# Joining cross-attention and the selective scan into one block, with the scan of tile 0 begun in the last attention step

## The chip, the cores and the metric

The program runs on the 8 NeuronCores of one Trainium2 chip. Each core takes 4 of the 32 sequences (64 tokens each, so 256 tokens) through the whole layer, and the cores exchange nothing. A core has TensorE (matmuls, results go to PSUM), VectorE, ScalarE, GpSimd (which has no access to PSUM) and a sync engine that issues most DMAs. The metric is the device time of the slowest core in microseconds (us).

## The reference, cut to what matters

Three residual branches follow one another, each on a layer norm of its input:

```python
x = x + xattn(layernorm(x), ctx)      # 16 heads of 128, 4 kv groups, rms-normed and rotated q and k, causal
x = x + scan(layernorm(x))            # the part that the change moves
h = layernorm(x)
x = x + ffn(h)                        # h plus self-attention, then a mixture of 16 experts
```

The scan has 256 channels and 16 states. A low-rank projection gives `dt_low` (128 wide), `B` and `C` (16 each); then

```python
dt = softplus(dt_low @ dt_proj.T + bias)
h[t] = exp(dt[t] * A) * h[t-1] + dt[t] * B[t] * x[t]     # A = -exp(A_log); for every channel and state
y[t] = sum over states of h[t] * C[t]  +  D * x[t]
```

## The kernel before, in words

The 256 tokens of a core are two tiles of 128 (two sequences each). The kernel is four functions, each a block of its own: `cross_attention`, `selective_scan`, `self_attention`, `mixture_of_experts`. A block holds one program per engine, written out by hand; engines meet at semaphores only, each engine runs its program in order, and at the end of a block all five meet.

**Cross-attention** runs eight steps, one for each pair of kv group g and tile t, in the order of `XA_ORDER` (L274): (0,0), (1,0), (0,1), (1,1), (2,0), (3,0), (2,1), (3,1). `run(s)` exists once per engine (ScalarE L445, VectorE L578, TensorE L802). In step s the softmax of step s is finished (`exps`, `normalise`, `p_turn`), its transposed probabilities are copied from bank T to `PT[0]` by ScalarE (L457) and to `PT[1]` by VectorE (L593), `values` multiplies them, the result is split into a high part by ScalarE (L469) and a low part by VectorE (L603), and 12 matmuls add it to `ACC[:, t]`. In between, the projections of step s+2 and the scores of step s+1 are made. GpSimd computes norms and scales (`norms`, L671).

Matrix products are taken in three passes over a high and a low part of each operand, so every weight piece that lands is rounded by ScalarE (`w.round`, L110) and its remainder is taken by VectorE or GpSimd (`w.rest`, L115). `XA_SPLITS` (L279) says which pieces are split in which step: the first list by ScalarE and VectorE in the middle of the step, the second by ScalarE and GpSimd at its end. `SA_SPLITS` and `ME_SPLITS` do the same for later stages. Pieces come in the order of `XA_PIECES` through 12 slots; the sync engine reloads a slot when its piece has been used.

**ScanInputs** (L159) prepares one tile for the scan: `moments`, `deviation` (GpSimd), `normalise`, `turn` (transpose), `keep`, `project`, `low_rank`, `split` (B and C into three bf16 parts), `expand`, `magnitude`, `exponential`, `logarithm`, `positive`, and `step_sizes`, which gives `dt` and `u = dt * x`. Tile 0 (`first`) is prepared in the last two steps of cross-attention; tile 1 (`second`) within the scan block.

**The scan** takes 16 batches q of four states for one half of the channels: batches 0 to 7 are tile 0, 8 to 15 tile 1. A batch needs: `spread_b` and `spread_c` (TensorE, 4 matmuls each, repeat the rows of B and C over the partitions), the decays (ScalarE, four exponentials, L947), the input `bx` (B times u: on VectorE from PSUM at L975, every third batch on GpSimd at L1025 from a copy that ScalarE made at L937), the scan (VectorE `tensor_tensor_scan`, L996), the read-out `cy` (VectorE, L983), a sum of four states to two (GpSimd, L1036), and `add_up` (TensorE, two matmuls that add into `Y`, L1069). At the end of the block VectorE adds `Y` to `X` (L1011).

Of the kernel before, what the change touches and what calls it, by code (L numbers as in the profile page):

```python
# [22 lines left out]
P = 128  # L23
# [6 lines left out]
HD = 128  # L30
# [253 lines left out]
def cross_attention(nc, X, xd, d, w, tables, first):  # L284
# [6 lines left out]
    with ExitStack() as ctx:  # L291
# [40 lines left out]
        scan_banks = [J[j_use[n][0]] for n in ("scan0", "scan1")]  # L332
        t_names = [("q", 0), ("k", 0)]
# [27 lines left out]
        def _(sp):  # L361
# [15 lines left out]
            for j in range(SLOTS, 2 * SLOTS - 1):  # L377
# [9 lines left out]
        def _(act):  # L387
# [56 lines left out]
            def run(s):  # L444
# [28 lines left out]
                if s == TILE0_LAST + 1:  # L473
                    first.keep(act, scan_banks[0])
# [399 lines left out]

# [837 lines left out]
```

## Time and profile before

| | us |
|---|---|
| median of 3 runs (lowest to highest) | 315.12 (313.81 to 315.62) |
| the profiled execution | 314.69 |
| its span, slowest core (the others: 308.1 to 312.6) | 312.9 |

The profile shows one execution on the slowest core, core 2. The span is the time from its first to its last instruction; 1.8 us of the execution lie around it. By the timeline the stages are: up to the first step of cross-attention 32.2 us, the eight steps to 122.2, the scan block to 168.8, self-attention to about 245.6, and the experts to the end. Busy shares of the whole span are PE 85%, VectorE 62%, ScalarE 56%, GpSimd 53%. In the timeline an instruction's start is followed by its duration, and an idle time before it stands in brackets with what ended it; the duration of a matmul contains its pipeline, so the distance from one start to the next tells more than the duration.

### The profile page before, as it was taken

How to read it: one execution, taken by the hardware profiler on the slowest of the kernel's cores; microseconds unless marked ns; L12 is line 12 of the kernel's file. 1: busy time of each engine (PE TensorE's matmuls, PEld its weight loads, DVE VectorE, ACT ScalarE, POOL GpSimd, SP SyncE). 2: the span in 40 equal slices, each digit the busy share in tenths (PEclk: the TensorE clock that was granted, in tenths of full speed). 3: DMA queues.
4: the chain of work that ended last, by engine and by line, in shares of the span. 5: the costliest groups of instructions: out<-in, count | busy, mean ns of one | idle time of the engine just before them, and what ended most of it. 6: DMA issues, size and time to landing. Idle time of an engine off the chain costs nothing. (4 is left out here: it accounts for less than half of the span.)

```text
span 312.9 us, 5574 instructions; the slowest of 8 cores (308.1 to 312.9 us)
## 1 busy us (share of the span) xinstructions
PE 265.2 (85%) x1922; PEld 243.1 (78%) x1922; DVE 193.7 (62%) x429; ACT 175.3 (56%) x542; POOL 166.5 (53%) x186
## 2 busy tenths in 40 slices
PE   4639797989999696776876899999998699999995
PEld 4429686878888585564655799999998699999994
DVE  2567767767767537997996444444445345767672
ACT  2363967867867675855520255555555256666631
POOL 3077676977876531456553057777665205443432
PEclk9756999999999899695557999999999999999999
DMA  6997452341233012000000020333333406654001
GB/s 155 269 319 256 81 168 69 108 154 62 68 134 104 32 69 69 1 2 0 0 0 2 0 69 2 137 117 103 101 101 103 153 0 161 194 160 145 2 0 36
DMA packets 11708, 28.98 MB, mean 93 GB/s; under 512 B 2368, under 2 KB 4672, under 8 KB 11456
## 3 DMA queue, kind: packets, MB, share of 16 engines
q1 hardware_dynamic: 10848, 26.16, 26.6%
q0 software_dynamic: 688, 2.39, 3.1%
q8 instruction: 16, 0.26, 0.4%
q14 instruction: 12, 0.10, 0.1%
q10 hardware_dynamic: 144, 0.07, 0.1%
HBM read 29.13 MB, written 0.26 MB: 94 GB/s over the span
## 5 line engine op out<-in xcount | busy, mean ns | idle before, releaser
L110 ACT ACTIVATE w_high<-w_raw 128x1024 fp32r<-128x1024 f32 (+1 forms) x53 | 50.2, 951 | 6.3 <-DMA w_raw<-w_attn_dram 6.3
L115 POOL TENSOR_TENSOR w_low<-w_raw,w_high 128x1024 fp32r<-128x1024 f32 (+1 forms) x22 | 49.1, 2232 | 7.6 <-ACT w_high L110 6.7
L115 DVE TENSOR_TENSOR w_low<-w_raw,w_high 128x768 fp32r<-128x768 f32 (+1 forms) x31 | 38.8, 1255 | 7.4 <-ACT w_high L110 7.4
L1546 POOL TENSOR_TENSOR me_HH<-me_hw,me_HH 128x256 fp32r<-128x256 f32 x25 | 22.2, 886 | 37.8 <-ACT me_HH L1448 37.7
L126 PE MATMUL xa_J<-w_high,xa_XT 128*128 128x512 f32 (+1 forms) x64 | 21.7, 390 | 7.6 <-DVE w_low L115 2.9
L126 PE MATMUL sa_J<-sa_HT,w_high 128*128 128x256 f32 x128 | 24.9, 292 | 0.9 <-DVE sa_HT L1241 0.9
L1285 POOL TENSOR_TENSOR sa_PR<-sa_PR,sa_rinv 128x256 f32<-128x256 f32 x16 | 9.8, 615 | 27.6 <-DVE sa_rinv L1218 27.6
L947 ACT ACTIVATE ss_decay<-si_dt,A 128x126 f32<-128x126 f32 x64 | 19.6, 391 | 7.5 <-POOL si_dt L263 4.7
L1069 PE MATMUL ss_Y<-ident,ss_cs 128*128 128x128 f32 x64 | 17.2, 425 | 7.2 <-POOL ss_cs L1036 7.2
L1036 POOL TENSOR_TENSOR ss_cs<-ss_cy 128x256 f32<-128x256 f32 x14 | 14.4, 1030 | 16.2 <-DVE ss_cy L983 16.2
L996 DVE TENSOR_TENSOR_SCAN ss_state<-ss_decay,ss_bx 128x512 f32<-128x512 f32 x16 | 21.7, 1354 | 2.1 <-POOL ss_bx L1025 2.1
L126 PE MATMUL me_ACC<-w_high,me_HH 128*128 128x256 f32 x100 | 22.4, 287 | 0.2
L1069 PEld LDWEIGHTS ss_Y<-ident,ss_cs 128*128 128x128 f32 x64 | 13.5, 300 | 10.1 <-POOL ss_cs L1036 10.0
L1448 ACT ACTIVATE me_HH<-me_hw 128x256 fp32r<-128x256 f32 x25 | 10.5, 419 | 18.7 <-DVE me_hw L1513 18.3
L126 PEld LDWEIGHTS sa_J<-sa_HT,w_high 128*128 128x128 f32 x128 | 19.8, 191 | 1.1 <-DVE sa_HT L1241 1.1
L126 PEld LDWEIGHTS xa_J<-w_high,xa_XT 128*128 128x128 f32 x64 | 12.5, 205 | 9.9 <-DVE xa_XT L518 3.2
L1175 ACT ACTIVATE sa_PR<-sa_S,sa_nmax 128x128 f32<-128x128 f32 x32 | 11.5, 365 | 14.1 <-DVE sa_nmax L1213 14.1
L126 PE MATMUL me_G<-me_HT,w_high 128*128 128x256 f32 x100 | 19.0, 284 | 0.4 <-issue 0.4
L398 ACT ACTIVATE xa_sq<-xa_J 128x128 f32<-128x128 f32 x56 | 14.8, 294 | 7.6 <-DVE xa_t L529 5.1
L126 PE MATMUL me_U<-me_HT,w_high 128*128 128x256 f32 x100 | 18.9, 282 | 0.0
L1513 DVE TENSOR_TENSOR me_hw<-me_C,me_hu 128x256 f32<-128x256 f32 x22 | 9.3, 425 | 15.1 <-PE me_C L1575 15.0
L126 PE MATMUL sa_J<-sa_HT,w_low 128*128 128x256 f32 x64 | 18.2, 284 | 0.0
(240 smaller groups left out, 879.7 us busy)
## 6 DMA issues: line engine op xcount, KB each, us to landing
w_raw<-w_attn_dram SPq DMA_DIRECT2D x28, 512.0 KB, 4.5
w_raw<-w_moe_dram SPq DMA_DIRECT2D x25, 384.0 KB, 3.5
sel_e<-sel_e_dram POOLq DMA_DIRECT2D x1, 1408.0 KB, 6.4
sel_bc<-sel_bc_dram POOLq DMA_DIRECT2D x1, 768.0 KB, 9.2
xa_ctx_raw<-ctxT_dram SPq DMA_DIRECT2D x2, 256.0 KB, 9.6
X<-x_dram SPq DMA_DIRECT2D x2, 128.0 KB, 6.9
out_dram<-X SPq DMA_DIRECT2D x1, 256.0 KB, 2.2
w_x<-xproj_dram SPq DMA_DIRECT2D x1, 160.0 KB, 12.6
```

What stands on the lines that cost most here:

```text
L110: act.activation(self.part(HI, j), self.raw(j), ACT.Copy).then_inc(self.rounded, 1)
L115: engine.tensor_tensor(self.part(LO, j), self.raw(j), self.part(HI, j), ALU.subtract).then_inc(self.ready(j)[0], 1)
L126: last = pe.matmul(out, lhs(a), rhs(b), start=start and (a, b) == THREE[0], stop=stop and (a, b) == THREE[-1], **kw)
L398: return act.activation(sq[:, head, :], src, ACT.Square, scale=HD ** -0.5, accum_out=ss[s % 2][:, head, :])
L947: last = act.activation(decay[q % DECAY_RING][:, m, :, 1:], inputs[t].dt[:, half, :].rearrange("p (b l) -> p b l", l=LEN)[:, :, 1:], ACT.E ...
L996: dve.tensor_tensor_scan(state[q % RING][:].rearrange("p m t -> p (m t)"), decay[q % DECAY_RING][:].rearrange("p m b l -> p (m b l)"), bx[ ...
L1036: pool.tensor_tensor(cs[q % RING][:], cy[q % RING][:, 0:2, :], cy[q % RING][:, 2:4, :], ALU.add).then_inc(cs_full, 1)
L1069: mm = pe.matmul(Y[:, t, half, :], cs[q % RING][:, m, :], ident[:], start=False, stop=q % PER_HALF == PER_HALF - 1 and m == 1, skip_group_ ...
L1175: last = act.activation(PR[h % 2][:, t, :], S[h % 2][:, t * P:(t + 1) * P], ACT.Exp, bias=nmax[h % 2][:, t:t + 1], accum_out=rsum[h % 2][: ...
L1285: pool.tensor_tensor(PR[h % 2][:], PR[h % 2][:], rinv[h % 2][:, :, None].broadcast_to([P, NT, P]), ALU.mult).then_inc(pr_full, 1)
L1448: act.activation(HH[i % 2][:, HI], hw[i % 2][:], ACT.Copy).then_inc(hh_hi, 1)
L1546: pool.tensor_tensor(HH[i % 2][:, LO], hw[i % 2][:], HH[i % 2][:, HI], ALU.subtract).then_inc(hh_full, 1)
```

## The change

- `XA_ORDER` becomes (0,0), (1,0), (0,1), (2,0), (3,0), (1,1), (2,1), (3,1): tile 0 has its last step at s=4 instead of s=5, so its residual is taken in step 5 instead of 6. `XA_SPLITS` is rewritten to suit: one piece (18) leaves cross-attention, `SA_SPLITS` starts at 18 instead of 19, and one more piece is split among the experts.
- `selective_scan` is gone as a block. Its work is a class `Scan` whose parts are called from the programs of the cross-attention block, now `cross_attention_and_scan`. Batches 0 and 1 of the scan stand inside step 7, batches 2 to 15 behind it, and tile 1's preparation stands among batches 2 to 8.
- Every `bx` is now made on GpSimd from a copy by ScalarE (before: 5 of 16). The sum of four states to two is gone; `add_up` has four matmuls instead of two. The decay ring has 4 buffers instead of 5, `state` and `cy` 2 instead of 3, B's banks are 2 instead of 3.
- The scan's banks are those of the projections and scores (`J`, `S`, and `T` for tile 1's preparation), its sums go into `ACC` itself, and the residual goes to a new tile `X1`.

```diff
-XA_ORDER = [(g, t) for pair in range(0, NG, 2) for t in range(NT) for g in (pair, pair + 1)]
+XA_ORDER = [(0, 0), (1, 0), (0, 1), (2, 0), (3, 0), (1, 1), (2, 1), (3, 1)]
+SCAN_STEP = XA_STEPS - 1
-XA_SPLITS = [([4], [5]), ([6, 7], [8]), ([9], [10]), ([11], [12]), ([13], [14]), ([15], [16]), ([17], [18]), ([], [])]
-SA_SPLITS = {h: 19 + h for h in range(HEADS - 1)}
+XA_SPLITS = [([4, 5], [6]), ([7, 8], [9]), ([], [10]), ([11], [12]), ([13], [14]), ([15], [16]), ([17], []), ([], [])]
+SA_SPLITS = {h: 18 + h for h in range(HEADS - 1)}
...
 # ScalarE, run(s)
-                if s == TILE0_LAST + 2:
+                if s == SCAN_STEP - 1:
                     first.low_rank(act, scan_banks[1])
+                    act.activation(tables["A"][:], tables["alog"][:], ACT.Exp).then_inc(tables["a_exp"], 1)
+                if s == SCAN_STEP:
+                    scan.decays(act, 0)
                 bank, n = t_use["p", s, 0]
...
-                if s == TILE0_LAST + 2:
+                if s == SCAN_STEP - 1:
                     first.magnitude(act, scan_banks[0])
-                    first.exponential(act)
+                if s == SCAN_STEP:
+                    scan.b_copy(act, 1)
+                    scan.decays(act, 1)
                 act.wait_ge(pv_done[1], s + 1)
...
+                if s == SCAN_STEP - 1:
+                    scan.b_copy(act, 0)
+                    first.exponential(act)
+                    first.logarithm(act)
...
+            for q in range(2, Q):
+                scan.b_copy(act, q)
+                if q == 7:
+                    second.magnitude(act, T[0])
+                    second.exponential(act)
+                    second.logarithm(act)
+                scan.decays(act, q)
+                if q == 4:
+                    second.keep(act, T[0])
+                if q == 5:
+                    second.low_rank(act, T[1])
...
 # VectorE
+                if s == SCAN_STEP:
+                    scan.states(dve, 0)          # ahead of the copy to PT[1]
...
+                if s == SCAN_STEP:
+                    scan.states(dve, 1)          # ahead of the low part of OT
+                    scan.read_out(dve, 0)
...
+            for q in range(2, Q):
+                scan.states(dve, q)
+                scan.read_out(dve, q - 1)
+                if q == 2:
+                    residual(1, XA_STEPS)
+                    second.moments(dve)
+                if q == 3:
+                    second.normalise(dve)
+                if q == 5:
+                    second.split(dve, T[1])
+                if q == 6:
+                    second.positive(dve, T[0])
+            scan.read_out(dve, Q - 1)
+            dve.wait_ge(scan.y_full, Q)
+            dve.tensor_tensor(X[:], ACC[:], X[:], ALU.add)
...
 # GpSimd, behind the eight steps
+            first.step_sizes(pool)
+            second.constants(pool)
+            for q in range(Q):
+                if q == 5:
+                    second.deviation(pool)
+                if q == PER_TILE:
+                    second.step_sizes(pool)
+                scan.input(pool, q)
...
 # TensorE
+                if s == SCAN_STEP:
+                    scan.spread_c(pe, 0)
+                    pe.wait_ge(exp_full[0], 2 * XA_STEPS)
+                    scan.spread_b(pe, 1)
                 p_turn(s, 0)
...
+                if s == SCAN_STEP:
+                    pe.wait_ge(exp_full[1], 2 * XA_STEPS)
+                    scan.spread_c(pe, 1)
+                    scan.spread_b(pe, 2)
                 values(s, 0)
...
+                if s == SCAN_STEP - 1:
+                    scan.skip(pe, 0)
+                    scan.spread_b(pe, 0)
+                if s == SCAN_STEP:
+                    scan.turn_over(pe, 1)        # ahead of the 12 matmuls into ACC
...
+            pe.wait_ge(x_full, NT)
+            for q in range(2, Q):
+                scan.turn_over(pe, q)
+                if q == 3:
+                    second.turn(pe, T[0])
+                if q == 4:
+                    second.project(pe, T[1])
+                if q == 5:
+                    second.expand(pe, T[0])
+                    scan.skip(pe, 1)
+            scan.add_up(pe, Q - 1)
...
+    def b_copy(self, act, q):
+        act.wait_ge(self.bb_full, q + 1)
+        if q >= 2:
+            act.wait_ge(self.bx_full, q - 1)
+        act.activation(self.b_all[q % 2][:], self.BB[q % 2], ACT.Copy).then_inc(self.b_full, 1)
+
+    def states(self, dve, q):
+        dve.wait_ge(self.decay_full, q + 1)
+        dve.wait_ge(self.bx_full, q + 1)
+        if q >= 2:
+            dve.wait_ge(self.cy_full, q - 1)
+        dve.tensor_tensor_scan(...).then_inc(self.state_full, 1)
+
+    def input(self, pool, q):
...
+        pool.wait_ge(self.b_full, q + 1)
+        if q >= self.BX_RING:
+            pool.wait_ge(self.state_full, q - self.BX_RING + 1)
+        pool.tensor_tensor(self.bx[q % self.BX_RING][:], self.b_all[q % 2][:], ..., ALU.mult).then_inc(self.bx_full, 1)
+
+    def turn_over(self, pe, q):
+        if q + 2 < Q:
+            self.spread_b(pe, q + 2)             # waits for the copy of batch q
+        if q + 1 < Q:
+            self.spread_c(pe, q + 1)             # waits for the read-out of batch q - 1
+        self.add_up(pe, q - 1)                   # 4 matmuls, fp32
```

The lines that begin with ` #` and the comments at the end of lines are not in the code; they say where a piece stands.

## Rows read from the trace of the kernel before

**Rows 1.** The page, part 2: granted TensorE clock, tenths, 40 slices of 7.8 us.

```profile
PEclk9756999999999899695557999999999999999999
```

**Rows 2.** Timeline, ScalarE: start us, us, engine, line; first exponentials of steps 1, 2, 3, 6, 7.

```profile
43.43 0.42 ACT L431 ACTIVATE xa_PR<-xa_S,xa_nmax 128x192 f32<-128x192 f32 x1 [0.88 <-DVE xa_nmax L565]
...
56.37 0.42 ACT L431 ACTIVATE xa_PR<-xa_S,xa_nmax 128x192 f32<-128x192 f32 x1 [0.89 <-DVE xa_nmax L565]
...
68.20 0.42 ACT L431 ACTIVATE xa_PR<-xa_S,xa_nmax 128x192 f32<-128x192 f32 x1 [0.88 <-DVE xa_nmax L565]
...
101.92 0.42 ACT L431 ACTIVATE xa_PR<-xa_S,xa_nmax 128x192 f32<-128x192 f32 x1 [0.88 <-DVE xa_nmax L565]
...
113.04 0.42 ACT L431 ACTIVATE xa_PR<-xa_S,xa_nmax 128x192 f32<-128x192 f32 x1
...
114.64 1.50 ACT L437 ACTIVATE xa_PR<-xa_PR,xa_rinv 128x192 f32<-128x192 f32 x4
```

**Rows 3.** Timeline, VectorE: two weight remainders in step 1; the last residual.

```profile
47.52 3.78 DVE L115 TENSOR_TENSOR w_low<-w_raw,w_high 128x1024 fp32r<-128x1024 f32 x2 [0.37 <-ACT w_high L110]
...
121.74 0.42 DVE L569 TENSOR_TENSOR X<-xa_ACC,X 128x256 f32<-128x256 f32 x1
```

**Rows 4.** Timeline, VectorE: scans and one read-out of the scan stage.

```profile
132.91 1.21 DVE L996 TENSOR_TENSOR_SCAN ss_state<-ss_decay,ss_bx 128x512 f32<-128x512 f32 x1
134.03 0.66 DVE L983 TENSOR_TENSOR ss_cy<-ss_CB,ss_state 128x512 f32<-128x512 f32 x1
...
145.85 1.66 DVE L996 TENSOR_TENSOR_SCAN ss_state<-ss_decay,ss_bx 128x512 f32<-128x512 f32 x1 [0.72 <-POOL ss_bx L1025]
```

**Rows 5.** Timeline, GpSimd: sums of states and one input of the scan stage.

```profile
133.06 1.57 POOL L1036 TENSOR_TENSOR ss_cs<-ss_cy 128x256 f32<-128x256 f32 x1 [1.74 <-DVE ss_cy L983]
134.60 1.26 POOL L1025 TENSOR_TENSOR ss_bx<-ss_b_all,si_u 128x512 f32<-128x512 f32 x1
...
145.71 0.72 POOL L1036 TENSOR_TENSOR ss_cs<-ss_cy 128x256 f32<-128x256 f32 x1
```

**Rows 6.** Timeline, TensorE: matmuls of single batches at full and at half clock.

```profile
136.65 0.71 PE L1069 MATMUL ss_Y<-ident,ss_cs 128*128 128x128 f32 x4
137.19 0.39 PE L1054 MATMUL ss_BB<-si_BC,sel_bc 96*128 96x128 bf16 x4
...
153.72 0.63 PE L1062 MATMUL ss_CB<-si_BC,sel_bc 96*128 96x128 bf16 x4
154.18 1.22 PE L1069 MATMUL ss_Y<-ident,ss_cs 128*128 128x128 f32 x4
155.20 0.63 PE L1054 MATMUL ss_BB<-si_BC,sel_bc 96*128 96x128 bf16 x4
```

**Rows 7.** Timeline, ScalarE: copy of B rows, then decays of three batches.

```profile
148.17 0.60 ACT L937 ACTIVATE ss_b_all<-ss_BB 128x512 f32<-128x512 f32 x1 [0.93 <-PE ss_BB L1054]
148.67 3.60 ACT L947 ACTIVATE ss_decay<-si_dt,A 128x126 f32<-128x126 f32 x12
```

**Rows 8.** Timeline: parts of a tile's preparation on TensorE, ScalarE and GpSimd.

```profile
114.20 1.16 PE L213 MATMUL xa_J<-si_XF,w_x 128*128 128x128 f32 x8
...
135.88 0.63 ACT L242 ACTIVATE si_az<-ss_M,dt_bias 128x128 f32<-128x128 f32 x2 [1.75 <-PE ss_M L235]
...
142.88 0.72 POOL L263 TENSOR_TENSOR si_dt<-si_rz,si_lz 128x256 f32<-128x256 f32 x1
```

**Rows 9.** Windows of 1.7 us: length, busy us (instructions) of PE to POOL, clock, DMA.

```profile
127.20:128.90 1.70, 0.61 (x4) 0.35 (x5) 1.70 (x3) 1.70 (x7) 1.65 (x2) 0.59 0.00 0
...
134.00:135.70 1.70, 1.68 (x18) 1.51 (x16) 1.62 (x5) 0.13 (x1) 1.70 (x2) 0.90 0.00 0
...
152.70:154.40 1.70, 1.70 (x13) 1.54 (x13) 1.02 (x2) 0.00 (x0) 1.43 (x2) 0.50 0.00 0
```

**Rows 10.** Timeline, VectorE: last scan, and the sum that closes the stage.

```profile
163.40 1.21 DVE L996 TENSOR_TENSOR_SCAN ss_state<-ss_decay,ss_bx 128x512 f32<-128x512 f32 x1
...
168.15 0.69 DVE L1011 TENSOR_TENSOR X<-ss_Y,X 128x512 f32<-128x512 f32 x1 [1.44 <-PE ss_Y L1069]
```

More of the change, by code:

```diff
@@ L332, in cross_attention @@
         scan_banks = [J[j_use[n][0]] for n in ("scan0", "scan1")]
+        scan = Scan(nc, ctx, X1, first, tables, [scan_banks[1], SB[0]], [scan_banks[0], SB[1]], ACC)
+        second = scan.second
         t_names = [("q", 0), ("k", 0)]
@@ L376, in _ @@
             load_tables(sp, tables, d)
-            for j in range(SLOTS, 2 * SLOTS - 1):
+            for j in range(SLOTS, 2 * SLOTS):
                 name, g = XA_PIECES[j - SLOTS]
@@ L870 @@
 CONVERTED_TABLES = (("sel_bc", "sel_bc"), ("smask_r", "smask"), ("sel_e", "sel_e"))
-def selective_scan(nc, X, w, tables, first):
-    WIDE = 4
-    PER_HALF = DSTATE // WIDE
-    PER_TILE = KD * PER_HALF
-    Q = NT * PER_TILE
-    RING, DECAY_RING, BB_RING = 3, 5, 3
-    ON_POOL = Q - 2
-    BY_POOL = [q for q in range(Q) if q % 3 == 2]
-    with ExitStack() as ctx:
-        second = ScanInputs(nc, ctx, X, 1, tables)
-        inputs = (first, second)
+WIDE = 4
+PER_HALF = DSTATE // WIDE
+PER_TILE = KD * PER_HALF
@@ new lines, in __init__ @@
+        self.tables = tables
+        self.decay = [sb(f"decay{j}", [P, WIDE, 2, LEN]) for j in range(self.DECAY_RING)]
+        self.b_all, self.state, self.cy = ([sb(f"{n}{j}", [P, WIDE, P]) for j in range(self.PAIR)] for n in ("b_all", "state", "cy"))
+        self.bx = [sb(f"bx{j}", [P, WIDE, P]) for j in range(self.BX_RING)]
+        self.second = ScanInputs(nc, ctx, X1, 1, tables)
+        self.inputs = (first, self.second)
+        self.BB, self.CB = ([bank[:, :].rearrange("p (m n) -> p m n", m=WIDE) for bank in banks] for banks in (bb_banks, cb_banks))
@@ new lines, in spread, with spread_b @@
+    def spread(self, pe, bank, q, row):
+        t, _, states = self.batch(q)
+        for m, n in enumerate(states):
+            mm = pe.matmul(bank[:, m, :], self.tables["sel_bc"][:, row + n, :], self.inputs[t].BC[:, :], start=True, stop=True)
+        return mm
+    def spread_b(self, pe, q):
+        if q == 0:
+            pe.wait_ge(self.tables["converted_in"], 16 * len(CONVERTED_TABLES))
+        if q % PER_TILE == 0:
+            pe.wait_ge(self.inputs[q // PER_TILE].bc_full, 1)
+        if q >= 2:
+            pe.wait_ge(self.b_full, q - 1)
+        self.spread(pe, self.BB[q % 2], q, 0).then_inc(self.bb_full, 1)
@@ new lines, in spread_c, with add_up @@
+    def spread_c(self, pe, q):
+        if q == 0:
+            pe.wait_ge(self.inputs[0].rz_full, 1)
+        if q >= 2:
+            pe.wait_ge(self.cy_full, q - 1)
+        self.spread(pe, self.CB[q % 2], q, DSTATE).then_inc(self.cb_full, 1)
+    def add_up(self, pe, q):
+        t, half, _ = self.batch(q)
+        pe.wait_ge(self.cy_full, q + 1)
+        for m in range(WIDE):
+            mm = pe.matmul(self.Y[:, t, half, :], self.cy[q % 2][:, m, :], self.tables["ident"][:], start=False,
+                           stop=q % PER_HALF == PER_HALF - 1 and m == WIDE - 1, skip_group_check=True)
+        mm.then_inc(self.y_full, 1)
@@ L1694, in perceiver_layer @@
         }
[L1695 to L1698 removed]
+        cross_attention_and_scan(nc, X, d["x"], d, w, tables)
         self_attention(nc, X, X2, d, w, tables)
```

269 lines of the change are left out of this document (71 added, 198 removed).

## The prediction, made before the change was run

> **What bounds the kernel now.** I read the page first, then the chain of waits, which lies wholly in the experts' stage and says nothing of the place of the change; then the clock row, the timeline of each engine from step 6 of cross-attention to the end of the scan block, and short windows over the same stretch. The reader should see three things. First, the clock row falls from 9 to 5 and 6 in the slices of the scan block [rows 1]: there TensorE has too little to do and runs at 1.2 instead of 2.4 GHz. Second, the scan block is VectorE's: the eight scans of tile 1 start between 145.85 and 163.40 us, 2.51 us apart [rows 4, 10], though a scan and a read-out take 1.12 and about 0.6 us from start to start [rows 4]. Third, VectorE and GpSimd shut each other out: the sum of 0.72 us takes 1.57 us when it starts just behind a scan, and a scan takes 1.66 us instead of 1.21 when it starts just behind a sum [rows 4, 5]. In cross-attention a step is a chain of short waits from softmax to scores, and a second remainder on VectorE lengthens it: step 1, with two (3.78 us together [rows 3]), lasts 12.94 us, step 2 with one 11.83 [rows 2].
>
> So what counts is the way from the start of step 7 (113.04 [rows 2]) to the end of the sum that closes the scan, 168.15 + 0.69 = 168.84 [rows 10]: 55.8 us, through the last residual (121.74 [rows 3]), scan 8 (145.85 [rows 4]) and scan 15 (163.40 [rows 10]). I take the new kernel over the same points.
>
> **Start of step 7.** Step 0 now splits three pieces, two of them on VectorE: the difference of steps 1 and 2 prices that at 1.1 us, half of the 3.78 at 1.9; I take 1.4. Step 1 keeps two on VectorE, but its context projection now waits for a GpSimd remainder made behind step 0: 0.2, because VectorE's two remainders cover it (it costs up to 1.4 without them). Step 2 has none on VectorE: between 0 and -1.9, and I take -0.8 because the same GpSimd wait holds TensorE there. Step 5 takes over tile 0's residual, moments and transpose: VectorE does them while it would wait for the projection, only the transpose lies on TensorE's way, 0.3. Step 6 has had no projections before either (11.12 us [rows 2]); it loses those, gets the splits, the skip matmuls and the first spread, and I take -0.5 (0 to -1.5), because the w_x matmuls at its start (1.16 us [rows 8]) should now hold the clock up. Sum +0.6 (bounds -2 to +3): step 7 starts at 113.6. Edits in the sync engine's queue come to nothing: the pieces 14 and 15 are loaded two steps later but are split only in steps 4 and 5. One more piece split among the experts is one ScalarE copy and one VectorE remainder on engines that are idle some 40% of the span by the page: 0, up to 0.5.
>
> **Inside step 7** (times from its start, S). Exponentials and normalising end at 3.1 [rows 2]. Then come, ahead of the copy to PT[0], the decays of batch 0: 12 take 3.60, so 1.2, done at 4.3 [rows 7]. GpSimd has made dt and u (0.72 each [rows 8]) and bx 0 (1.26 [rows 5]) by 3.0. VectorE's scan 0 (1.12) ends at 5.5, its copy to PT[1] at 6.1; ScalarE's copy of B (0.50) and decays 1 end at 6.6 [rows 7]; scan 1 runs from 6.75 to 7.85, read-out 0 to 8.45. TensorE has `turn_over(1)` ahead of the output matmuls: spread_c(2) waits for read-out 0, then add_up(0) takes eight instructions, 1.1 us (four take 0.54 at full clock [rows 6]). The 12 output matmuls, at 0.12 each as the eight w_x matmuls [rows 8], then end at 11.35 and the residual starts at 11.4, where it was 121.74 - 113.04 = 8.7 [rows 2, 3]. The attention of tile 1 is 2.7 us later for three scans of sixteen.
>
> **Batches 2 to 8.** TensorE waits for the residual (11.8), VectorE adds the moments; scan 3 starts at 12.5. From there tile 1's preparation stands in the engines' in-order queues and holds what is queued behind it. VectorE's `normalise` waits for `deviation`, which GpSimd has behind input 4, which cannot run while scan 3 does (13.7 to 14.9); its two small operations I put at 0.85, by the 0.72 us of a GpSimd operation [rows 8]: ready 15.75, so scan 4 starts at 16.2. ScalarE's `keep` waits for the transpose (16.9) and copy 5 is behind it: scan 5 at 18.8. `low_rank` waits for the projection (1.16 [rows 8]) behind add_up(3): 21.0, copy and decays 6 are behind it: scan 6 at 22.9. `magnitude` (0.63 [rows 8]), exponential and logarithm stand between copy 7 and decays 7: scan 7 at 26.0. dt and u (1.45 with the wait for scan 7's share) and then input 8 (1.26): scan 8 at S + 29.1 = 142.7. That is with TensorE at full clock. If it falls to half in step 7 (its duty there is like that before 127.20, where it fell [rows 9]), add_up(0) and the outputs take twice as long (+2.6) and so does the next batch, until unbroken work lifts it again as at 134.00 [rows 9]; worked through, scan 8 is then at S + 32.3. I take half of these 3.2 us, S + 30.7 = 144.3, against 145.85: **-1.55** (bounds -3.15 and +1.0).
>
> **Batches 8 to 15.** A batch needs of VectorE 1.12 + 0.6 = 1.72 [rows 4]; of ScalarE 0.50 + 1.2 = 1.7 [rows 7]; of TensorE at full clock 0.54 x 2 + 2 x 0.22 = 1.5, at half clock 1.02 x 2 + 0.46 + 0.43 = 2.93 [rows 6], the 0.22 being half of 0.46; of GpSimd 1.21. But scan and input have all operands in SBUF and exclude each other [rows 4, 5]: 1.12 + 1.21 = 2.33, and the read-out, whose one operand is in PSUM, lies beside the input. I take 2.33; bounds are 1.75 (no exclusion, ScalarE's own time) and 2.93 (half clock). Seven distances: 16.3 against 17.55, **-1.25** (-5.3 to +3.0). The Trainium skill, SBUF — State Buffer, "Who interferes with whom", says that a VectorE instruction with two SBUF inputs and a GpSimd instruction that reads SBUF lock each other out for their whole length. By that rule this change gives away what moving inputs to GpSimd seems to free, since each now stands in a lock that only five of sixteen stood in before; the sums of states, which were in it too, are gone. By that rule the sum stands as above; without it the seven distances would come to 12.3 us and the kernel to 4.0 us less.
>
> **The end.** Scan 15 1.12, two read-outs 1.2, then the rest of two add_ups of 1.1 each, of which the first starts at 1.75: 3.95, plus 0.69 for the sum: 4.7 against 5.44, **-0.7** (+1.1 at half clock, where one add_up is 2.04).
>
> Self-attention and the experts follow with the same work but for that piece: 0. Sum: -1.55 - 1.25 - 0.7 = **-3.5 us** on the profiled execution's 314.69 (span 312.9), so **311.2 us**. That execution lies 0.4 below the median of 315.12; against the median it is -1.2%. What this measurement can tell from no change is about 0.5%, 1.6 us: faster is below 313.5, slower above 316.7.
>
> **The rivals.**
> (a) Overlap at its best: the clock never falls and the queues hold nothing longer than worked out. -3.15 - 1.25 - 0.7 = -5.1, 309.6, and 306.5 if VectorE and GpSimd also interleave better than 2.33. For it: TensorE gets twice the adding up per batch. Against: it wants the clock up through step 7, where TensorE stands waiting for read-out 0 and for the residual. 0.12.
> (b) The coupling is dearer: between scans 3 and 8 each distance is 4.0 us (my longest, scan 5 to 6, is 4.1) instead of 3.3. +3.5: 314.7, no change. For it: before, preparation stood among batches whose inputs VectorE mostly made itself, and scan 8 still waited 0.72 us for GpSimd [rows 4]; now each input passes a bank of two, a copy of two and GpSimd. Against: what holds the queue is short. 0.20.
> (c) The slower side, one mechanism: TensorE stays at half clock from step 7 to the end of the scan. Place: spread and add_up of each batch; price 2.93 instead of 2.33 a batch, from the point where 2.93 exceeds the lock's 2.33 TensorE sets the pace. Scan 8 at S + 35.3, seven distances 20.5, end 6.5: 175.9 against 168.84, +7.1, 321.8; with the clock back for half the way 318. For it: the window at 152.70 shows TensorE busy throughout and still at half clock, and the whole second tile ran so [rows 1, 9]. Against: in the window at 134.00 it rose, with TensorE busy for 1.68 of 1.70 us, and at half clock the new batches would leave it no pause. 0.18.
> (d) The change doesn't overlap what it says: only three of sixteen scans have started by the end of step 7, and the last residual is 2.7 us later. This is in my sum, it is no case of its own.
>
> **How the numbers follow.** My forecast (308.5 to 313.4, likeliest 311.2) 0.50, (a) 0.12, (b) 0.20, (c) 0.18. Faster: 0.50 + 0.12 = 0.62; within 0.5%: 0.20; slower: 0.18. The range leaves out the upper half of (c) and a little below (a): 306.5 to 317.5.
>
> **What would show it right or wrong.** In the timeline of the changed kernel: step 7's first exponential at 113 to 114.5; residual 1 at 11 to 12 us behind it; scans 3 to 8 at distances of 2.6 to 4.1 with VectorE idle ahead of scans 5, 6 and 7 for ScalarE's decays or GpSimd's input; scans 8 to 15 at 2.3 to 2.4 with GpSimd's inputs stretched to about 2.3 us or scans to 1.7, in turn. The clock row should show 9 in the slices of tile 1's scans; 5 there means (c). The forecast is wrong if scans of tile 1 stand at 1.8 (no exclusion) or 2.9 (TensorE), if scan 8 starts after S + 34, or if the steps 0 to 2 move the start of step 7 by over 2 us.

## The result: slower, and not where the change was made

The kernel after takes 332.03 us in the median (331.68 to 341.12, 5 runs) against 314.83 (313.81 to 315.62, 5 runs): ratio 1.0563, 95% interval 1.0533 to 1.0593. In the run of 341.12 us the cores of one die showed a lower granted clock than the others, so ratios here and below leave such runs out. I had predicted 311.2, range 306.5 to 317.5. The profiled execution took 332.03 us, its spans 326.7 to 330.2.

Over the stretch that the prediction was about, its sum came near (-2.8 us for -3.5), partly because two of its terms missed in opposite directions; it lost everything in a stage that it gave one sentence. Means over the eight cores, from the timelines; the closing sum is counted from its start here and below, which makes the stretch 0.7 us shorter than to its end:

| | before | after | change |
|---|---|---|---|
| step 7's first exponential | 110.9 | 112.0 | +1.1 |
| from there to the start of the sum that closes the scan | 55.1 | 51.2 | -3.9 |
| from there to the end of the span | 144.9 | 165.0 | **+20.1** |
| span | 310.8 | 328.2 | +17.4 |

**The page.** The kernel after, slowest core (7): the header and the busy line, the clock row, the chain that ended last (by engine, then by line), and two groups with busy us, mean ns and the idle time before them.

```profile
span 330.2 us, 5692 instructions; the slowest of 8 cores (326.7 to 330.2 us)
PE 266.8 (81%) x1986; PEld 245.1 (74%) x1986; DVE 186.1 (56%) x414; ACT 182.7 (55%) x553; POOL 168.2 (51%) x184
...
PEclk9858999999999999958599999999999999999998
...
PE 15%; DVE 7%; issue 3%; ACT 1%; POOL 1%; DVEq 0%; POOLq 0%
PE me_G L126 7%; DVE w_low L115 6%; PE me_U L126 5%; PE me_ACC L126 1%; PE me_C L1559 1%; DVE me_hw L1497 1%; PE me_C L1580 0%; ACT me_sqs L1411 0%; DVE me_XF L1452 0%; POOL me_HH L1530 0%; POOL me_rr L1526 0%; PE me_G L1573 0%; ACT me_HT L1415 0%; ACT me_HH L1432 0%; DVE X L1512 0%
...
L126 PE MATMUL me_G<-me_HT,w_high 128*128 128x256 f32 x100 | 20.5, 298 | 15.8 <-DVE w_low L115 15.4
L1497 DVE TENSOR_TENSOR me_hw<-me_C,me_hu 128x256 f32<-128x256 f32 x22 | 9.3, 425 | 34.2 <-PE me_C L1559 34.1
```

And of the kernel before, which has the same chain in the same place, the lines that answer:

```profile
PE 18%; DVE 1%; ACT 1%; POOL 1%; issue 0%; DVEq 0%; POOLq 0%
...
L126 PE MATMUL me_G<-me_HT,w_high 128*128 128x256 f32 x100 | 19.0, 284 | 0.4 <-issue 0.4
```

In the busy line VectorE, ScalarE and GpSimd idle more than before; nobody became a busy-time bound. The chain says it: before, it was TensorE's alone; after, VectorE's weight remainders (`w_low`) take 6% of the span in it, and the gate matmuls (`me_G`) wait 15.4 us for them. By the list of waits they do it 20 times, up to 0.8 us each.

**One unit of the experts, before.** A unit is one piece of expert weights. VectorE's program is `scale(i + 3)`, which waits for `spread` of unit i+3 (the matmul into `me_C`), and behind it `w.rest` of the piece of unit i + lead. The timeline of VectorE, and of TensorE over the same unit:

```profile
261.19 0.42 DVE L1513 TENSOR_TENSOR me_hw<-me_C,me_hu 128x256 f32<-128x256 f32 x1 [1.45 <-PE me_C L1575]
261.54 0.95 DVE L115 TENSOR_TENSOR w_low<-w_raw,w_high 128x768 fp32r<-128x768 f32 x1
...
263.80 0.95 DVE L115 TENSOR_TENSOR w_low<-w_raw,w_high 128x768 fp32r<-128x768 f32 x1
```

```profile
260.88 0.28 PE L1575 MATMUL me_C<-me_CWS,sel_e 128*128 128x256 f32 x1
...
261.47 0.41 PE L126 MATMUL me_ACC<-w_high,me_HH 128*128 128x256 f32 x2
261.71 0.40 PE L126 MATMUL me_G<-me_HT,w_high 128*128 128x256 f32 x2
...
263.98 0.40 PE L126 MATMUL me_G<-me_HT,w_high 128*128 128x256 f32 x2
```

The remainder begun at 261.54 ends at 262.49. With a lead of six units (`SA_SPLITS` starts at 19) it is the one that the gate matmuls at 263.98 need: 1.5 us to spare. With a lead of five (it starts at 18) the same instruction, in the same place, is needed by the matmuls at 261.71: 0.8 us late, in every unit, since it cannot move ahead of the `scale` that waits for `me_C`.

**One unit, after.** The chain of waits (start, us, what):

```profile
259.70 0.94 PE me_G L126 x6
260.65 0.72 PE me_U L126 x6
261.36 0.13 PE me_C L1559
261.50 0.03 issue
261.52 0.06 DVE me_hw L1497
261.58 0.28 issue
261.86 0.96 DVE w_low L115
262.82 0.14 issue
262.96 0.95 PE me_G L126 x6
```

and TensorE's timeline at its first line:

```profile
258.53 0.40 PE L126 MATMUL me_ACC<-w_high,me_HH 128*128 128x256 f32 x2
259.70 0.48 PE L126 MATMUL me_G<-me_HT,w_high 128*128 128x256 f32 x2 [0.77 <-DVE w_low L115]
```

It is a closed loop: gates, `me_C`, VectorE's multiply, the remainder, gates. Round it takes 262.96 - 259.70 = 3.26 us where a unit took 2.26 (261.54 to 263.80). The wait that the profile prints is 0.77 us, but it costs 0.93: from the start of the last pair ahead of the gates to the gates it is 1.17 us (258.53 to 259.70), and before it was 0.24 (261.47 to 261.71), since the gates then started while that pair was still in the pipeline. The first pair of gates takes 0.08 us more (0.48 instead of 0.40). Together they are the 1.0 us. (The 0.94 for six gates in the chain contains the end of the last one and is no longer than before.) The kernel has 25 units, 20 of them behind the first five: 20 x 1.0 = 20 us, close to the table's 20.1.

### The profile page after: what moved, and what is told of

It reads as the page before. It is cut to its first block and busy times, and to the rows that moved or that the text cites. A ratio compares the mean times of both kernels' runs of the same rounds, so it can differ in the third digit from the quotient of the medians.

```text
span 330.2 us, 5692 instructions; the slowest of 8 cores (326.7 to 330.2 us)
## 1 busy us (share of the span) xinstructions
PE 266.8 (81%) x1986; PEld 245.1 (74%) x1986; DVE 186.1 (56%) x414; ACT 182.7 (55%) x553; POOL 168.2 (51%) x184
## 5 line engine op out<-in xcount | busy, mean ns | idle before, releaser
L115 POOL TENSOR_TENSOR w_low<-w_raw,w_high 128x1024 fp32r<-128x1024 f32 (+1 forms) x21 | 47.2, 2248 | 1.1
L115 DVE TENSOR_TENSOR w_low<-w_raw,w_high 128x768 fp32r<-128x768 f32 (+1 forms) x32 | 37.5, 1176 | 7.5 <-ACT w_high L110 7.5
L126 PE MATMUL me_G<-me_HT,w_high 128*128 128x256 f32 x100 | 20.5, 298 | 15.8 <-DVE w_low L115 15.4
L1031 POOL TENSOR_TENSOR ss_bx<-ss_b_all,si_u 128x512 f32<-128x512 f32 x16 | 23.3, 1462 | 16.8 <-ACT ss_b_all L999 15.4
L126 PEld LDWEIGHTS me_G<-me_HT,w_high 128*128 128x128 f32 x100 | 15.1, 188 | 19.5 <-issue 18.9
L1014 DVE TENSOR_TENSOR_SCAN ss_state<-ss_decay,ss_bx 128x512 f32<-128x512 f32 x16 | 22.5, 1407 | 9.2 <-POOL ss_bx L1031 5.9
L1067 PE MATMUL xa_ACC<-ident,ss_cy 128*128 128x128 f32 x128 | 22.7, 337 | 0.0
L126 PEld LDWEIGHTS xa_J<-w_high,xa_XT 128*128 128x128 f32 x64 | 12.5, 205 | 11.2 <-ACT xa_sq L407 3.9
L1067 PEld LDWEIGHTS xa_ACC<-ident,ss_cy 128*128 128x128 f32 x128 | 20.6, 246 | 0.0
L1426 ACT ACTIVATE me_sg<-me_G 128x256 f32<-128x256 f32 x25 | 9.4, 382 | 18.6 <-PE me_G L126 18.5
```

Source lines behind the costliest of these rows:

```text
L115: engine.tensor_tensor(self.part(LO, j), self.raw(j), self.part(HI, j), ALU.subtract).then_inc(self.ready(j)[0], 1)
L126: last = pe.matmul(out, lhs(a), rhs(b), start=start and (a, b) == THREE[0], stop=stop and (a, b) == THREE[-1], **kw)
L1014: dve.tensor_tensor_scan(self.state[q % 2][:].rearrange("p m t -> p (m t)"), self.decay[q % self.DECAY_RING][:].rearrange("p m b l -> p (m ...
L1031: pool.tensor_tensor(self.bx[q % self.BX_RING][:], self.b_all[q % 2][:], self.inputs[t].u[:, half, None, :].broadcast_to([P, WIDE, P]), AL ...
L1067: mm = pe.matmul(self.Y[:, t, half, :], self.cy[q % 2][:, m, :], self.tables["ident"][:], start=False, stop=q % PER_HALF == PER_HALF - 1 a ...
```

## The experiments

Ratios are to the kernel before, run on the same chip at the same time. "From step 7" is the mean over cores from step 7's first exponential to the closing sum (before 55.1, after 51.2).

### Is it the lead, or the overlap?

**e1**, the kernel after with the lead of six:

```diff
-XA_SPLITS = [([4, 5], [6]), ([7, 8], [9]), ([], [10]), ([11], [12]), ([13], [14]), ([15], [16]), ([17], []), ([], [])]
-SA_SPLITS = {h: 18 + h for h in range(HEADS - 1)}
+XA_SPLITS = [([4, 5], [6]), ([7, 8], [9]), ([], [10]), ([11], [12]), ([13], [14]), ([15], [16]), ([17], [18]), ([], [])]
+SA_SPLITS = {h: 19 + h for h in range(HEADS - 1)}
```

> The changed kernel with one thing undone: piece 18 is split in cross-attention again (step 6, by ScalarE and GpSimd), so that the remainder of an expert unit's weights is taken six units ahead again and not five. Theory (lead): the changed kernel lost its 17 us only in the experts' stage, because there VectorE takes the remainder of unit u behind the scaling of unit u-2, and TensorE wants it in the very next group of matmuls: the distance of units goes back from 3.26 to 2.26 us, 20 units give back 20 us, and the kernel takes 312 us (before: 314.8), the scan keeping the 2.9 us that it won. Rival (queues and slots: the later reloads of slots by the new order of steps, or another place of buffers, slow the experts): it stays at 328 to 332.

**e2**, the kernel before with the lead of five:

```diff
-XA_SPLITS = [([4], [5]), ([6, 7], [8]), ([9], [10]), ([11], [12]), ([13], [14]), ([15], [16]), ([17], [18]), ([], [])]
-SA_SPLITS = {h: 19 + h for h in range(HEADS - 1)}
+XA_SPLITS = [([4], [5]), ([6, 7], [8]), ([9], [10]), ([11], [12]), ([13], [14]), ([15], [16]), ([17], []), ([], [])]
+SA_SPLITS = {h: 18 + h for h in range(HEADS - 1)}
```

> The kernel before with only that one piece moved: piece 18 leaves cross-attention, remainders of the experts are taken five units ahead. Theory (lead): units at 3.26 us, 20 us more, 334 to 335. Rival (the merged block is needed for the loss): 315.

**e3**, the kernel after with the lead of five, but the remainder ahead of the waiting instruction on VectorE:

```diff
             for i in range(UNITS):
-                if i + 3 < UNITS:
-                    scale(i + 3)
                 if i < len(ME_SPLITS):
                     w.rest(dve, ME_SPLITS[i])
+                if i + 3 < UNITS:
+                    scale(i + 3)
```

> The changed kernel, lead of five units kept, but in the experts' VectorE program the remainder stands ahead of the scaling instead of behind it. Theory (it is the place in VectorE's in-order queue that makes five too few): units go back to 2.26 us, 312 us, as with the lead of six. Rival (the work itself is too much: one more piece in the stage loads VectorE or ScalarE): a gain of under 5 us, 327 or more.

Measured: e2 334.83 us (two runs), ratio 1.0653 (1.0625 to 1.0682), so the kernel before, without any overlap of attention and scan, loses the same by that one number. e3 312.81, ratio 0.9940 (0.9913 to 0.9967): the loss goes with nothing but the order of two calls. e1 314.33, ratio 1.0006 (0.9983 to 1.0028). The page of e2 has the row of the kernel after, the page of e3 that of before:

```profile
L126 PE MATMUL me_G<-me_HT,w_high 128*128 128x256 f32 x100 | 20.6, 299 | 15.8 <-DVE w_low L115 15.4
```

```profile
L126 PE MATMUL me_G<-me_HT,w_high 128*128 128x256 f32 x100 | 19.0, 284 | 0.4 <-issue 0.4
```

From the closing sum to the end it is 145.0 us in e1, 164.8 in e2, 145.5 in e3. Rival explanations (the overlap leaves banks, buffers or a clock behind that slow the later stages) fall with e2 and e3. e1 missed its time: the experts' stage came back as expected, but from step 7 it took 52.6 us, not 51.2. Its GpSimd timeline shows why, at the start of step 7 of core 0:

```profile
113.58 2.36 POOL L115 TENSOR_TENSOR w_low<-w_raw,w_high 128x1024 fp32r<-128x1024 f32 x1 [7.57 <-ACT w_high L110]
115.90 0.72 POOL L263 TENSOR_TENSOR si_dt<-si_rz,si_lz 128x256 f32<-128x256 f32 x1
116.70 0.72 POOL L265 TENSOR_TENSOR si_u<-si_dt,si_XF 128x256 f32<-128x256 f32 x1
...
117.50 1.27 POOL L1031 TENSOR_TENSOR ss_bx<-ss_b_all,si_u 128x512 f32<-128x512 f32 x1
```

The remainder of piece 18 went to GpSimd's queue, ahead of dt, u and the first input, and scan 0 started 5.5 us behind step 7 instead of 4.4.

### Is the lead free when it is put elsewhere?

**e4**, the kernel before with `XA_ORDER` and the splits of steps 0 to 2 of the change and nothing else:

```diff
-XA_ORDER = [(g, t) for pair in range(0, NG, 2) for t in range(NT) for g in (pair, pair + 1)]
+XA_ORDER = [(0, 0), (1, 0), (0, 1), (2, 0), (3, 0), (1, 1), (2, 1), (3, 1)]
```

> The kernel before with only the order of steps of the change and the splits of steps 0 to 2 that go with it; scan block, lead of six and the rest as before. Tile 0 is prepared one step earlier, and the scan still waits for the block. The trace of the changed kernel has step 7 starting at 113.33 instead of 113.04. Theory: 0 to 1 us slower than before (315 to 316), nothing is won by the order alone. Rival (the order itself wins or loses over 2 us): outside 313 to 317.

Measured 314.41, ratio 0.9995 (0.9973 to 1.0017). The order alone gives nothing; what the scan gains comes from the overlap.

**e5**, the kernel after with one more piece on VectorE in step 2, so that the lead is six and GpSimd's queue is free in step 7:

```diff
-XA_SPLITS = [([4, 5], [6]), ([7, 8], [9]), ([], [10]), ([11], [12]), ([13], [14]), ([15], [16]), ([17], []), ([], [])]
-SA_SPLITS = {h: 18 + h for h in range(HEADS - 1)}
+XA_SPLITS = [([4, 5], [6]), ([7, 8], [9]), ([10], [11]), ([12], [13]), ([14], [15]), ([16], [17]), ([18], []), ([], [])]
+SA_SPLITS = {h: 19 + h for h in range(HEADS - 1)}
```

> The kernel after, with one more piece of the experts' gate weights split during the cross-attention (VectorE takes piece 10 in step 2, piece 17's remainder goes to GpSimd in step 5, VectorE takes 18 in step 6), so that SA_SPLITS starts at 19 and the lead is six units again, and nothing of GpSimd's stands ahead of dt, u and the first input. Lead theory with the queue theory for e1: experts 67.5 us as before, the scan's end at step 7 + 51.2 as in the kernel after, step 7 at +1.1 to +1.4: 311.5 to 312.3. If e1's loss (52.6 instead of 51.2 us from step 7 to the X sum) was not GpSimd's remainder of piece 18: 313 to 314. If the experts' stage pays for the overlap itself and not for the lead: above 325.

Measured 313.02 us, ratio 0.9929 (0.9893 to 0.9965), from step 7 51.2 as in the kernel after, to the end 145.0 as before. The expected 311.5 to 312.3 is missed by some 0.7 us; by the ratio the gain is 2.2 us (1.1 to 3.4). The time lies at the edge of the 313 to 314 that I had given to the other case, but from step 7 on the 51.2 came as expected; what is missing lies ahead of step 7, which starts 2.0 us later than before instead of 1.1 to 1.4. The added piece costs 0.3 us in step 2 (11.82 instead of 11.54), and on four cores step 6 takes 12.0 us instead of 10.36. So with the lead put right, the change is worth about 2 us of the 3.5 I gave it.

### What sets the scans' distance?

**e6** is e5 with `second.deviation` ahead of input 4 instead of 5 on GpSimd. **e7** is e6 with ScalarE's copies of B for batches 5 and 6 ahead of tile 1's `keep` and `low_rank`.

```diff
 # e6, GpSimd
             for q in range(Q):
-                if q == 5:
+                if q == 4:
                     second.deviation(pool)
...
 # e7 besides, ScalarE
             for q in range(2, Q):
-                scan.b_copy(act, q)
+                if q not in (5, 6):
+                    scan.b_copy(act, q)
...
                 if q == 4:
+                    scan.b_copy(act, 5)
                     second.keep(act, T[0])
                 if q == 5:
+                    scan.b_copy(act, 6)
                     second.low_rank(act, T[1])
```

> e5 with GpSimd's rstd of tile 1 (the deviation) one input earlier, ahead of input 4 instead of input 5. Wait theory: VectorE's 1.30 us of waiting in front of si_xn for rstd goes, and the steps behind it move with it: 0.5 to 1.3 us less than e5. Rival, that input 4 comes later by the deviation's length and scan 4 waits for it instead, and the lock between scan and input swallows the rest: the same as e5 within 0.3 us, or up to 0.5 slower.

> e6 with ScalarE's copies of B for scans 5 and 6 ahead of tile 1's silu copies on its queue, so that inputs 5 and 6 on GpSimd don't wait behind tile 1's preparation. If the in-order queue of ScalarE holds the inputs: 0.5 to 1.5 us less than e6. Rival, that GpSimd itself is the late one (its inputs of about 2 us each, one behind the other): no difference from e6 within 0.3 us, or tile 1's preparation later by 0.5.

e6: 311.95, ratio 0.9907 (0.9881 to 0.9932), from step 7 50.8. VectorE's 1.30 us of waiting for `rstd` is gone, but of it only 0.3 us arrive at scan 8 (24.31 us behind scan 0 instead of 24.57). The instruction that waited is now the one that is stretched, 1.35 us instead of 0.41: input 4 started 0.07 us ahead of it on GpSimd, and it ends 0.15 us behind that input. The first of GpSimd's two small operations is stretched too, 0.98 us instead of 0.18, beside scan 3 (VectorE, then GpSimd):

```profile
124.28 1.22 DVE L1014 TENSOR_TENSOR_SCAN ss_state<-ss_decay,ss_bx 128x512 f32<-128x512 f32 x1
...
126.16 1.35 DVE L195 TENSOR_SCALAR si_xn<-xa_X,si_mv,si_rstd 128x256 f32<-128x256 f32 x1
```

```profile
124.50 0.98 POOL L189 TENSOR_TENSOR si_rstd<-si_mv,si_eps 128x1 f32<-128x1 f32 x1 [0.67 <-DVE si_mv L179]
...
126.09 1.27 POOL L1031 TENSOR_TENSOR ss_bx<-ss_b_all,si_u 128x512 f32<-128x512 f32 x1
```

e7: 312.71, ratio 0.9931 (0.9903 to 0.9959), from step 7 51.6: no gain, rather a loss. Input 5 does come earlier, straight behind input 4, but so it falls beside scan 4, which takes 2.27 us instead of 1.23, and scan 5 takes 2.05. The copy's place in ScalarE's queue did hold the input; on four cores what it cost is paid in the exclusion instead, and scan 8 stands 24.5 us behind scan 0. On the other four it stands at 25.7, with 1.3 us more between scans 5 and 7; core 2, one of them, has a granted clock of 0.56 from 132 to 135 us, where core 0, one of the first four, keeps 1.00.

**e8** is e5 with GpSimd's product `bx` replaced by `pool.memset(self.bx[q % self.BX_RING][:], 0.5)`: it leaves the scan's inputs out of the computation.

> e5 with GpSimd's product u x B of every scan replaced by a memset of the same tile, so the scan's inputs are left out of the computation. Contention theory (a scan of VectorE beside a product of GpSimd with two bf16 operands take turns): scans of 2.0 to 2.2 us fall to their 1.2 to 1.6 alone, the distance of scans 8 to 15 from about 2.55 to 1.8 to 2.0 us, X sum 5 to 8 us earlier from step 7. Rival, that ScalarE's decays set the distance of scans: it stays within 0.2 us of 2.55.

Measured 304.79 us (one run); from step 7 44.8, 6.4 us less; scans 8 to 15 start 2.02 us apart (14.16 over seven, mean of the cores) where they were 2.55 (17.89). Every one of them takes 1.23 us. (By the trace the product's operands are f32, not bf16 as I had written.) In the kernel after (first fence VectorE, second GpSimd) four of the eight are stretched to between 1.43 and 2.22, where an input is running; others take 1.22 but wait for their input:

```profile
142.27 2.22 DVE L1014 TENSOR_TENSOR_SCAN ss_state<-ss_decay,ss_bx 128x512 f32<-128x512 f32 x1 [1.38 <-POOL ss_bx L1031]
...
145.20 1.66 DVE L1014 TENSOR_TENSOR_SCAN ss_state<-ss_decay,ss_bx 128x512 f32<-128x512 f32 x1
...
150.05 1.22 DVE L1014 TENSOR_TENSOR_SCAN ss_state<-ss_decay,ss_bx 128x512 f32<-128x512 f32 x1 [0.68 <-POOL ss_bx L1031]
...
152.69 1.22 DVE L1014 TENSOR_TENSOR_SCAN ss_state<-ss_decay,ss_bx 128x512 f32<-128x512 f32 x1 [0.83 <-POOL ss_bx L1031]
...
155.07 2.22 DVE L1014 TENSOR_TENSOR_SCAN ss_state<-ss_decay,ss_bx 128x512 f32<-128x512 f32 x1 [0.57 <-POOL ss_bx L1031]
```

```profile
140.91 2.50 POOL L1031 TENSOR_TENSOR ss_bx<-ss_b_all,si_u 128x512 f32<-128x512 f32 x2
...
151.32 1.28 POOL L1031 TENSOR_TENSOR ss_bx<-ss_b_all,si_u 128x512 f32<-128x512 f32 x1 [1.36 <-DVE ss_state L1014]
152.96 3.25 POOL L1031 TENSOR_TENSOR ss_bx<-ss_b_all,si_u 128x512 f32<-128x512 f32 x2 [0.36 <-ACT ss_b_all L999]
```

The two inputs that start at 140.91 run to 143.41; the scan that starts at 142.27 ends at 144.49, 1.08 behind that, nearly a scan's own length: it did its work when the inputs were through. The Trainium skill, SBUF — State Buffer, "Who interferes with whom", says that a VectorE instruction with two SBUF inputs contends with a GpSimd instruction that reads SBUF; these rows agree. e8 prices the product at some 0.5 us a scan. That is not the exclusion alone, as the memset is also shorter than the product (0.53 instead of 1.27 us).

### A version that takes both out

**e9** is e6 with the inputs of scans 9 to 15 made by VectorE straight from B's bank, one scan ahead, without ScalarE's copy; **e10** the same from scan 3 on.

```diff
                 scan.states(dve, q)
+                if scan.VECTOR_FROM <= q + 1 < Q and q + 1 != PER_TILE:
+                    scan.vector_input(dve, q + 1)
                 scan.read_out(dve, q - 1)
...
+    def vector_input(self, dve, q):
...
+        dve.tensor_tensor(self.bx[q % self.BX_RING][:], self.BB[q % 2], self.inputs[t].u[:, half, None, :].broadcast_to([P, WIDE, P]),
+                          ALU.mult).then_inc(self.bx_full, 1)
```

(`VECTOR_FROM` is 9 or 3; input 8 of e10 comes behind the read-out.)

> e6 with the inputs of scans 9 to 15 made by VectorE straight from B's bank (as 11 of 16 were in the kernel before), one scan ahead, and no ScalarE copy for them. If the exclusion of scan and GpSimd input sets the pace of those scans, it goes, and VectorE's own work sets it: 1.14 for a scan and about 0.58 each for input and read-out (start to start, as the read-out), 2.3 instead of 2.55 us; seven distances 16.1 instead of 17.9: 1.5 to 1.9 us less than e6, ratio to the kernel before about 0.985. Rival, that the pace is TensorE's or ScalarE's behind bank and copy: 2.5 or more, no gain, since B's bank is then held until VectorE comes to it.

> e9 with the inputs of scans 3 to 15 on VectorE, so GpSimd makes inputs 0 to 2 only and has deviation, dt and u to itself, and ScalarE's queue loses six more copies. VectorE gets some 0.58 x 5 = 2.9 us more between scans 3 and 8, where in e6 it waits some 5 us in all, about 1.1 of it ahead of scan 5 for GpSimd. If the waits there are for GpSimd's inputs: scan 8 one to two us earlier and the kernel 1 to 2 us below e9. Rival, that the preparation of tile 1 sets it (VectorE's added work then comes on top of waits for ScalarE and TensorE): scan 8 up to 2 us later, the same as e6 or worse.

e9: 310.78, ratio 0.9907 (0.9872 to 0.9942), from step 7 50.4. The stretched scans are gone, scans 9 to 15 all take 1.23 us; but the distance is 2.54, not 2.30. e10: 311.40, ratio 0.9905 (0.9878 to 0.9932), from step 7 50.3: scan 8 stands 24.13 us behind scan 0 instead of 24.31, and VectorE now waits there for ScalarE's decays (0.59 and 0.62 us). Both expected gains missed. The reason for e9 can be read in its timeline of VectorE:

```profile
149.43 0.66 DVE L1051 TENSOR_TENSOR ss_bx<-xa_J,si_u 128x512 f32<-128x512 f32 x1
150.01 0.68 DVE L1029 TENSOR_TENSOR ss_cy<-xa_J,ss_state 128x512 f32<-128x512 f32 x1
150.83 1.22 DVE L1021 TENSOR_TENSOR_SCAN ss_state<-ss_decay,ss_bx 128x512 f32<-128x512 f32 x1
```

From input to read-out 0.58 us, from read-out to scan 0.82. With two buffers of `state` the scan writes the one that the read-out just ahead of it is reading, so it has to wait for its end, on its own engine. The profile prints no idle time there. Whether that is the 0.24 us, e11 tests.

**e11** is e9 with three `state` buffers, as the kernel before had:

```diff
     def states(self, dve, q):
...
-        if q >= 2:
-            dve.wait_ge(self.cy_full, q - 1)
+        if q >= 3:
+            dve.wait_ge(self.cy_full, q - 2)
```

(and `state[q % 3]` for `state[q % 2]` in `states` and `read_out`). **e12** is the same edit on e6, with the inputs still on GpSimd.

> e9 with three buffers for the scan's state instead of two, as the kernel before had. In e9 a scan follows the read-out ahead of it by 0.81 us from start to start, where an instruction that doesn't wait for its neighbour follows a read-out by 0.58. If that is the wait for the read-out's end, because it reads the buffer that the scan writes: the distance of scans 9 to 15 falls from 2.53 to 2.30, seven times 0.23 is 1.6 us less than e9, some more in scans 3 to 8 at most; ratio to the kernel before about 0.985. Rival, that the gap is the scan's own start: 2.53 as before.

> e6 (inputs on GpSimd) with three buffers for the state. If the exclusion of scan and input sets the pace of scans 8 to 15 there, the same wait is hidden behind it: 2.4 to 2.55 a scan, at most 1 us less than e6. If the two-buffer wait set it: 2.55 - 0.23 = 2.3, 1.6 us less than e6.

e11: 309.93 us, ratio 0.9835 (0.9810 to 0.9861), the lowest of all versions that compute the whole layer; scans 9 to 15 are 2.31 apart, from step 7 48.9.

```profile
149.44 0.67 DVE L1051 TENSOR_TENSOR ss_bx<-xa_S,si_u 128x512 f32<-128x512 f32 x1
150.02 0.68 DVE L1029 TENSOR_TENSOR ss_cy<-xa_S,ss_state 128x512 f32<-128x512 f32 x1
150.62 1.22 DVE L1021 TENSOR_TENSOR_SCAN ss_state<-ss_decay,ss_bx 128x512 f32<-128x512 f32 x1
```

e12: 312.33, ratio 0.9913 (0.9886 to 0.9940): no gain over e6 in time or from step 7 (50.8 in both); scans 8 to 15 are 2.51 apart in the mean (2.49 to 2.53). The third buffer is worth 1.5 us where VectorE's own work sets the pace, and next to nothing where the inputs are GpSimd's. That e6 (2.55) and e9 (2.54) lie side by side is chance: e9 took the exclusion out, and put an input of 0.58 us on VectorE in its place. With the inputs left out and two buffers (e8), VectorE's own pace was 2.02, far below 2.55, so only moving the inputs made the buffers count.

What stays open is the first half: from scan 0 to scan 8 it is 24.1 to 24.6 us in e5, e6, e9, e10, e11 and e12 alike. e8 brings it to 22.3, so GpSimd's share is about 2 us; what of the rest is ScalarE's queue and what the chain of tile 1's preparation was not taken apart.

## Why the prediction was wrong, step by step

**Start of step 7**, forecast +0.6, measured +0.3 on the slowest cores and +1.1 in the mean. Steps 0 to 6 of core 7 after sum to 81.1 us against 80.8 of core 2 before; step by step, forecast and measured: step 0 +1.4 and +1.1, step 1 +0.2 and 0.0, step 2 -0.8 and -0.3, step 5 +0.3 and +0.2, step 6 -0.5 and -0.8. The mean over cores moved by more, because on three cores before step 6 took 9.5 us instead of 11.0. Near at every step.

**Inside step 7 and batches 2 to 8.** Behind S, forecast at full clock and measured (core 7): scan 0 4.4 and 4.4, scan 1 6.75 and 6.75, residual 11.4 and 11.6, scan 3 12.5 and 12.7, scan 4 16.2 and 16.1, scan 5 18.8 and 19.0, scan 6 22.9 and 22.8, scan 7 26.0 and 25.5, scan 8 29.1 and 28.9. The 1.6 us that I added for half clock were not needed: up to 138 us the granted clock was 1.00 and it fell only behind the preparation, so scan 8 came 2.8 us earlier than before in the mean over cores, where I had 1.55. The windows show it (length, busy us of PE, PEld, DVE, ACT, POOL, clock, DMA share, GB/s).

```profile
138.00:141.00 3.00, 1.58 (x17) 1.40 (x18) 2.52 (x4) 2.98 (x10) 2.73 (x4) 0.87 0.00 0
141.00:144.00 3.00, 2.79 (x16) 2.46 (x16) 1.73 (x1) 1.34 (x6) 2.40 (x2) 0.50 0.00 0
144.00:147.00 3.00, 1.88 (x11) 1.88 (x12) 2.87 (x4) 1.58 (x5) 1.27 (x1) 0.50 0.00 0
147.00:150.00 3.00, 3.00 (x19) 2.88 (x19) 2.24 (x3) 1.75 (x5) 1.28 (x1) 0.50 0.00 0
150.00:153.00 3.00, 3.00 (x33) 2.90 (x32) 2.12 (x3) 2.35 (x7) 1.32 (x2) 0.93 0.02 5
```

**Batches 8 to 15**, forecast 16.3 against 17.55 before, measured 17.9 on core 7 and 17.8 in the mean. So tile 1's batches, forecast to gain 1.25 us, were 0.2 us slower than before: this term had the wrong sign, and the sum came out near only because scan 8 was early by as much. That scan and input hold each other up is shown (the stretched rows, e8, e9), but at 2.55 a scan and not 2.33. I had added 1.12 and 1.21, distances between neighbours on one engine. Where the turns pass from engine to engine the whole durations count, and a little between them: scan from 150.05, 1.22; 0.05; input from 151.32, 1.28; 0.09; the next scan at 152.69, which is 2.64. Not every batch runs so (distances from 2.15 to 2.93), and no run takes this apart; e12 shows that the third `state` buffer, whose loss I had listed and never priced, is not it.

**The end**, forecast 4.7, measured 5.7 on core 7: 165.89 - 160.15. Its last 24 adding matmuls took 4.59 us, with the clock at 0.50 from 158 to 164 us; in (c) I had 6.5 for half clock throughout. In the mean over cores the end took 5.2, 0.2 less than before.

```profile
160.57 4.59 PE L1067 MATMUL xa_ACC<-ident,ss_cy 128*128 128x128 f32 x24
```

Up to here the sum of the forecast was -3.5 us (-1.55, -1.25, -0.7), and the mean over cores measured is -3.9 + 1.1 = **-2.8** (-2.8, +0.2, -0.2). That they are so near is in part luck.

**The experts: the step that failed.** "One more piece split among the experts is one ScalarE copy and one VectorE remainder on engines that are idle some 40% of the span by the page: 0, up to 0.5." It measured 20 us. The sentence prices the piece by busy time and counts it once. But the edit changed a number that 20 units share, the lead, and what it took away was no busy time but the 1.5 us to spare in each. And I had put the chain of waits aside, since it "lies wholly in the experts' stage and says nothing of the place of the change", though one line of the change was in that very stage. The two timelines above are of the kernel before: move the need one unit forward, and 0.8 us late times 20 gives 16 us before any run; with it the forecast would have read 327.

None of my rivals held this. The slower side that I named, (c), was TensorE at half clock through the whole scan; the clock did fall, to 0.50 from 141 to 150 us and again from 158 to 164, but scans 8 to 15 stayed 2.55 apart on average, where (c) has 2.93. The clock row has 5, 8 and 5 in the slices of tile 1's scans, where I had written that 5 means (c): that sign misled. (c) had the right sign of the change and the wrong mechanism.

## What to carry to other kernels

When a constant that sets how far ahead work is prepared changes by one, find the instruction that makes the piece, what it stands behind in its engine's queue, and when its reader wants it; the slack there times the number of rounds is the price, whatever the engines' idle shares say. A chain that ended last and isn't yours is where no slack is left: every line of a change that touches it comes first. And price every buffer count that a change lowers: two buffers where the writer comes just behind the reader cost a wait for the reader's end, even on one engine (0.22 us a scan here, once nothing else was later).

## What the runs showed of the hardware

- A scan beside a GpSimd product of two SBUF operands took up to 2.22 us instead of 1.23 (2.27 in e7); a read-out, whose one operand is in PSUM, kept its 0.67 us beside the same products. VectorE's `si_xn` of 0.41 us took 1.35 beside such a product (e6), and a GpSimd operation of 128x1 took 0.98 instead of 0.18 beside a scan.
- A scan that has to wait for the read-out just ahead of it on VectorE starts 0.22 us later (0.82 against 0.60 from start to start, e9 and e11). This shows in no column of idle time, only in the distance of starts.
- A wait on TensorE that the profile prints as 0.77 us cost 1.0, at an unchanged clock of 1.00: 0.93 from start to start across it, as the last pair ahead of it no longer overlaps with what follows, and 0.08 in the first pair behind it.
- Half clock cost little amid the scans and about a microsecond at their end: with the clock at 0.50 from 144 to 150 us three scans came 2.37 and 2.48 us apart, no further than later ones at 0.93 to 1.00 (2.38 to 2.93), but from scan 15 on, where TensorE's adding is what is left, core 7 took 5.7 us, with the clock at 0.50 up to 164 us, and e9 took 4.6, with the clock at 1.00. In e11 seven cores need 44.4 us from scan 0 to the closing sum, and the eighth, with the lower clock at the end, 45.5.
